# Attention blocks of a network: places of the PSUM bank jobs, whole-image convolution taps, and the rest of the query/key split kept in the bank

### Which function is being tuned?

```python
def attention(x, qkv_w, proj_w, pe_w):
    b, c, h, w = x.shape
    n = h * w
    qkv = conv1x1(x, qkv_w).reshape(b, NUM_HEADS, 2 * KEY_DIM + HEAD_DIM, n)
    q, k, v = jnp.split(qkv, [KEY_DIM, 2 * KEY_DIM], axis=2)
    attn = jax.nn.softmax(jnp.einsum('bhdn,bhdm->bhnm', q, k) * SCALE, axis=-1)
    out = jnp.einsum('bhdj,bhij->bhdi', v, attn).reshape(b, c, h, w)
    out = out + dwconv3x3(v.reshape(b, c, h, w), pe_w)     # 3x3, one filter per channel
    return conv1x1(out, proj_w)
...
for i in range(N_BLOCKS):                                  # 3 layers
    bf = bf + attention(bf, qkv_w[i], proj_w[i], pe_w[i])
    bf = bf + fmffn(bf, fc1_w[i], fc1_b[i], cw[i], fc2_w[i], fc2_b[i])   # fc1, gelu, 4x4 Fourier filter, fc2
```

### What was edited?

The nine convolution taps of an image are done once over the whole image, at places 14, 18, ..., 46, instead of twice over half images (18 instructions). Since the convolution then ends once per image, multiplying a half of the attention output by its inverse sums and adding it to the convolution become two functions; for the first half the addition moves to place 50. The split of queries and keys writes what remains after the first bf16 part back into the PSUM bank and not into an SBUF tile, its second half comes one place after the first (it was two), and the next bank job then waits for all four operations of the split and not for two. Many bank jobs move to head 3, the last place of a chunk.

```diff
-SPLIT_LAG = 2
+SPLIT_LAG = 1
...
-CONV_AT = [[14 + 2 * t for t in range(9)], [1 + 2 * t for t in range(9)]]
+CONV_AT = [14 + 4 * t for t in range(9)]
+ADD_FIRST_AT = 50
...
-QK_AT = [(0, 0), (1, 1)]
-PROJ_AT = [(2, 2), (3, 0)]
+QK_AT = [[(0, 3), (3, 3)], [(0, 3), (2, 3)]]
+PROJ_AT = [[(1, 3), (2, 3)], [(1, 3), (2, 1)]]
...
-V_AT = [[(12, 2), (12, 2)], [(12, 2), (13, 2)]]
-V_T_AT = [[(13, 0), (13, 2)], [(15, 0), (15, 2)]]
+V_AT = [[(12, 2), (12, 3)], [(12, 2), (13, 2)]]
+V_T_AT = [[(13, 1), (13, 3)], [(15, 0), (15, 2)]]
...
-FC1_AT = [[(7, 1), (7, 2), (9, 0), (9, 2), (11, 3), (12, 0)],
+FC1_AT = [[(5, 1), (5, 3), (7, 3), (8, 3), (10, 3), (11, 3)],
           [(7, 0), (7, 1), (10, 0), (10, 3), (11, 0), (11, 2)]]
...
-                    nc.vector.scalar_tensor_tensor(rest[:], bank[:], ROOT_SCALE, parts[:, 0, at], ALU.mult,
+                    nc.vector.scalar_tensor_tensor(bank[:], bank[:], ROOT_SCALE, parts[:, 0, at], ALU.mult,
                                                    ALU.subtract).then_inc(split_step, 1)
                 else:
...
-                    nc.vector.tensor_copy(parts[:, 1, at], rest[:]).then_inc(split_step, 1)
+                    nc.vector.tensor_copy(parts[:, 1, at], bank[:]).then_inc(split_step, 1)
...
-                    nc.vector.tensor_tensor(parts[:, 2, at], rest[:], parts[:, 1, at],
+                    nc.vector.tensor_tensor(parts[:, 2, at], bank[:], parts[:, 1, at],
                                             ALU.subtract).then_inc(split_step, 1)
...
-                nc.vector.tensor_tensor(norm[:, at], pv_ps[:], norm[:, at], ALU.mult).then_inc(norm_step, 1)
-                dve.wait_ge(norm_step, 2 * half + 1)
-
-                dve.wait_ge(conv_taps, 9 * half + 9)
-                nc.vector.tensor_tensor(flat[:, at], flat[:, at], norm[:, at], ALU.add).then_inc(norm_step, 1)
+                nc.vector.tensor_tensor(norm[:, at], pv_ps[:], norm[:, at], ALU.mult).then_inc(norm_step[hf], 1)
+
+            def add_finished(j, hf):
+
+                at = slice(HALF * hf, HALF * hf + HALF)
+                flat = att[:].rearrange("p a b -> p (a b)")
+                dve.wait_ge(norm_step[hf], j + 1)
+                dve.wait_ge(conv_taps, 9 * j + 9)
+                nc.vector.tensor_tensor(flat[:, at], flat[:, at], norm[:, at], ALU.add).then_inc(att_step, 2)
...
-            def conv(j, hf, n):
+            def conv(j, n):
...
-                r0, r1 = max(r0, rows * hf), min(r1, rows * hf + rows)
...
                     if kind == "qk":
-                        pe.wait_ge(split_step, 8 * (j - dj + 2) + (4 * n + 2))
+                        pe.wait_ge(split_step, 8 * (j - dj + 2) + (4 * n + 4))
```

More of the change, by code:

```diff
@@ L729, in bank_jobs @@
         if early:
-            add("qk", n, QK_AT[n])
+            add("qk", n, QK_AT[s][n])
         if prep:
@@ L735, in bank_jobs @@
         if post:
-            add("proj", n, PROJ_AT[n])
+            add("proj", n, PROJ_AT[s][n])
         if prep if n else attn:
@@ L765, in layers @@
     parts = sb(st, "parts", [P, 3, POS], BF16)
-    rest = sb(st, "rest", [P, HALF])
     q_st = [sb(st, f"q_st{u}", [P, HEADS, POS], BF16) for u in range(2)]
@@ L797, in layers @@
     y_buf = [v[:], norm[:], *(t[:].rearrange("p m c -> p (m c)") for t in v_t)]
-    cv2 = rest[:].rearrange("p (t o) -> p t o", t=CT)
+    cv2 = parts[:, 0:2].rearrange("p s n -> p (s n)").bitcast(F32)[:, 0:HALF].rearrange("p (t o) -> p t o", t=CT)
     y_ps = [max_ps[n // 2][:, HALF * (n % 2):HALF * (n % 2) + HALF] for n in range(4)]
@@ L828, in layers @@
     pv_done = sem(st, "pv_done")
-    norm_step = sem(st, "norm_step")
+    norm_step = [sem(st, f"norm_step{h}") for h in range(2)]
+    att_step = sem(st, "att_step")
     conv_taps = sem(st, "conv_taps")
@@ L930, in spread @@
                 sp.wait_ge(inv_out, 16 * half + 16)
-                wait_from(sp, norm_step, 2 * half - 2)
+                wait_from(sp, att_step, 2 * half - 2)
                 for h in range(HEADS):
@@ L967, in _ @@
                 item(first, 0)
-                wait_from(sp, conv_taps, 18 * first)
+                wait_from(sp, conv_taps, 9 * first)
                 sp.dma_start(w_pe[:], io["L1_conv_pe_w"][layer]).then_inc(pe_w_in, 16)
@@ L1258, in finish @@
                 at, half = slice(HALF * hf, HALF * hf + HALF), 2 * j + hf
-                flat = att[:].rearrange("p a b -> p (a b)")
                 dve.wait_ge(pv_done, NT * (half + 1))
                 dve.wait_ge(norm_in[hf], 16 * HEADS * (j + 1))
-                nc.vector.tensor_tensor(norm[:, at], pv_ps[:], norm[:, at], ALU.mult).then_inc(norm_step, 1)
-                dve.wait_ge(norm_step, 2 * half + 1)
-                dve.wait_ge(conv_taps, 9 * half + 9)
-                nc.vector.tensor_tensor(flat[:, at], flat[:, at], norm[:, at], ALU.add).then_inc(norm_step, 1)
+                nc.vector.tensor_tensor(norm[:, at], pv_ps[:], norm[:, at], ALU.mult).then_inc(norm_step[hf], 1)
[5 more added lines that the diff above has]
+                nc.vector.tensor_tensor(flat[:, at], flat[:, at], norm[:, at], ALU.add).then_inc(att_step, 2)
             def maximum(half, odd, unit):
@@ L1290, in invert_sums @@
                 nc.vector.reciprocal(row_inv[:], row_sum[:, odd]).then_inc(inv_ready, 1)
-            def conv(j, hf, n):
-                (dy, dx), rows = offsets[n], SIDE // 2
+            def conv(j, n):
+                dy, dx = offsets[n]
                 (r0, r1), (c0, c1) = rect(dy), rect(dx)
-                r0, r1 = max(r0, rows * hf), min(r1, rows * hf + rows)
                 img = v[:].rearrange("p (a b) -> p a b", b=SIDE)
@@ L1306, in conv @@
                 else:
-                    dve.wait_ge(conv_taps, 18 * j + (9 * hf + n))
+                    dve.wait_ge(conv_taps, 9 * j + n)
                     nc.vector.scalar_tensor_tensor(dst, src, w, dst, ALU.mult, ALU.add).then_inc(conv_taps, 1)
@@ L1317, in read_out @@
                 if kind == "v" and n == 0:
-                    wait_from(dve, conv_taps, 18 * (j + 1))
+                    wait_from(dve, conv_taps, 9 * (j + 1))
                 if kind == "rows":
@@ L1377, in step @@
                             finish(j, 0) if hf else finish(j - 1, 1)
+                            if not hf:
+                                add_finished(j - 1, 1)
+                        if attn and HEADS * c + h == ADD_FIRST_AT:
+                            add_finished(j, 0)
                         for kind, n, piece in jobs[c, h]:
@@ L1381, in step @@
                         before = divmod(HEADS * c + h - SPLIT_LAG, HEADS)
[L1382 to L1385, removed]
+                        if early and before in QK_AT[s]:
+                            split(j, QK_AT[s].index(before), True)
+                        if attn and HEADS * c + h in CONV_AT:
+                            conv(j, CONV_AT.index(HEADS * c + h))
             def leave(r, later):
@@ L1441, in job @@
                     pe.wait_ge(proj_w_in, 16 * (i // N_IMG) + 16)
-                    pe.wait_ge(norm_step, 4 * i + 4)
+                    pe.wait_ge(att_step, 4 * i + 4)
                     last = nc.tensor.matmul(bank[:], w_proj[:], att[:].rearrange("p a b -> p (a b)")[:, at],
@@ L1496, in values @@
                 if m == 0:
-                    wait_from(pe, norm_step, 4 * j + (2 * hf - 1))
+                    wait_from(pe, norm_step[1 - hf], j + hf)
                 pe.wait_ge(prob_ready, 64 * j + HEADS * (c + 1))
```

### What does the profiler show before the change?

How to read it: one execution, slowest core, us unless ns; L and a number is a source line. 1 busy time by engine, 2 the same in 40 slices (tenths; PEclk the granted TensorE clock), 3 DMA queues, 4 the chain that set the end, 5 groups by cost and what they waited for, 6 DMA issues and landing times.

```text
span 4967.4 us, 70526 instructions
## 1 busy us (share of the span) xinstructions
PE 4166.9 (84%) x17522; PEld 1490.6 (30%) x17522; DVE 3831.5 (77%) x4911; ACT 3729.6 (75%) x6655; POOL 2378.3 (48%) x3621
## 2 busy tenths in 40 slices
PE   3898788888888888888888888888888888888887
PEld 1333222332232233223223323322332332233234
DVE  7894387878878887887888788788878878888732
ACT  1221398888888888888888888888888888888842
POOL 6400005436544743754564374456437445643754
PEclk9897799999999999999999999999999999999988
DMA  5324323112121221222112121211312121121135
GB/s 207 144 110 174 92 48 68 30 26 44 27 46 26 35 38 25 48 52 46 27 33 40 24 46 27 40 33 27 71 26 46 27 36 36 25 46 27 21 141 202
DMA packets 128912, 283.50 MB, mean 57 GB/s; under 512 B 31088, under 2 KB 37744, under 8 KB 121712
## 3 DMA queue, kind: packets, MB, share of 16 engines
q1 hardware_dynamic: 128624, 280.95, 23.9%
HBM read 189.76 MB, written 91.10 MB: 57 GB/s over the span
## 4 chain that ended last, share of the span: by engine, by line
PE 31%; issue 22%; DVE 16%; ACT 11%; POOL 7%; DVEq 1%; ACTq 1%; DMA 0%; POOLq 0%; SPq 0%
PE bank L1469 8%; PE pv_ps L1501 7%; DVE neg_max L1270 6%; PE max_ps L1516 5%; ACT max_ps L1203 5%; PE s_ps L1487 4%; ACT prob L1193 4%; PE bank L1451 3%; DVE att L1308 3%; POOL z L1098 2%; POOL z L1046 2%; POOL tmp L1046 1%; ACT hid L1180 1%; DVE hid L1351 1%; POOL hid L1046 1%
## 5 line engine op out<-in xcount | busy, mean ns | idle before, releaser
L1270 DVE TENSOR_REDUCE neg_max<-max_ps 128x1 f32<-128x1024 f32 x1536 | 1865.1, 1217 | 518.0 <-PE max_ps L1516 466.9
L1193 ACT ACTIVATE prob<-s_ps 128x512 f32<-128x512 f32 x3072 | 1757.5, 613 | 539.8 <-PE s_ps L1487 523.7
L1203 ACT ACTIVATE max_ps<-max_ps,neg_max 128x1024 f32<-128x1024 f32 x1536 | 1698.0, 1105 | 81.0 <-DVE neg_max L1270 78.6
L1516 PE MATMUL max_ps<-k_st,q_st 96*128 96x512 bf16 x3072 | 955.2, 393 | 340.9 <-ACT max_ps L1203 320.6
L1487 PE MATMUL s_ps<-q_st,k_st 99*128 99x512 bf16 x3072 | 1173.0, 392 | 79.2 <-ACT prob L1193 59.0
L1501 PE MATMUL pv_ps<-prob,v_t 128*32 128x512 f32 x6144 | 865.6, 637 | 1.0 <-ACT prob L1193 1.0
L1098 POOL TENSOR_TENSOR z<-tmp 128x256 f32<-128x256 f32 x144 | 100.9, 726 | 1480.5 <-DVE tmp L1359 1478.6
L1487 PEld LDWEIGHTS s_ps<-q_st,k_st 99*128 99x128 bf16 x3072 | 298.8, 97 | 1114.7 <-ACT prob L1193 836.2
L1046 POOL TENSOR_TENSOR tmp<-hid 128x512 f32<-128x512 f32 (+1 forms) x288 | 332.6, 1208 | 588.5 <-ACT hid L1180 574.1
L1308 DVE SCALAR_TENSOR_TENSOR att<-v,w_pe,att 128x496 f32<-128x496 f32 (+3 forms) x768 | 593.4, 773 | 0.1
L1469 PE MATMUL bank<-z,w_fc 128*128 128x256 f32 (+3 forms) x2304 | 516.4, 359 | 46.8 <-DVE v L1336 24.8
(11 more groups left out here) (125 smaller groups left out, 3886.0 us busy)
## 6 DMA issues: line engine op xcount, KB each, us to landing
parts_scratch<-parts SPq DMA_DIRECT2D x48, 768.0 KB, 4.5
q_st<-parts_scratch SPq DMA_DIRECT2D x288, 128.0 KB, 6.8
k_st<-parts_scratch SPq DMA_DIRECT2D x288, 128.0 KB, 7.3
xa<-in_x SPq DMA_DIRECT2D x32, 1024.0 KB, 7.9
norm<-inv_scratch SPq DMA_DIRECT2D x384, 64.0 KB, 2.0
x_scratch<-xa SPq DMA_DIRECT2D x16, 1024.0 KB, 4.1
x<-x_scratch SPq DMA_DIRECT2D x12, 1024.0 KB, 5.6
fc_freq_scratch<-fc_f SPq DMA_DIRECT2D x3, 3072.0 KB, 9.8
```

Of the source, the lines that this page charges most:

```text
L1193: nc.scalar.activation(prob[c % 2][:, h, :], s_ps[i % 2][:], ACT.Exp).then_inc(prob_ready, 1)
L1203: nc.scalar.activation(max_ps[unit % 2][:], max_ps[unit % 2][:], ACT.Exp, bias=neg_max[:, odd, unit:unit + 1], accum_out=row_sum[:, odd, u ...
L1270: nc.vector.tensor_reduce(neg_max[:, odd, unit:unit + 1], max_ps[unit % 2][:], op=ALU.max, axis=AX.X, negate=True).then_inc(max_ready, 1)
L1516: last = nc.tensor.matmul(max_ps[unit % 2][:, keys], q_st[at][0:KQ, h, first:first + P], k_st[at][0:KQ, h, keys], start=True, stop=True)
```

### How long did it take before?

| what | value |
| --- | --- |
| time, median of 3 (lowest, highest) | 4969.36 us (4969.27, 4970.97) |
| the profiled execution: its time, its span | 4969.18 us, 4967.4 us |
| busy share: TensorE, VectorE, ScalarE, GpSimd | 84%, 77%, 75%, 48% |
| granted TensorE clock, mean of the core | 0.949 |
| chain of work that ended last, by engine | TensorE 31%, issue 22%, VectorE 16%, ScalarE 11%, GpSimd 7% |
| VectorE copying one bank, 128x512, from PSUM (L1351) | 682 ns each |
| VectorE multiplying one bank into SBUF (L1247) | 692 ns each |

### Faster or slower?

The edit cost 2.7% of the run time.

The changed kernel takes 5105.73 us (median of four runs, 5096.68 to 5113.62) against 4970.16 us for the kernel before beside it: a ratio of 1.0272, 95% interval 1.0258 to 1.0286. It is slower, by 136 us. The profiled execution has a span of 5111.8 us.

What follows compares the result with a forecast made beforehand. No single engine was taken to bound the attention steps, the odd step being nearly full of TensorE. Gains of 0.7% and 0.9% less 0.6% gave 1.0% of 4170 us, about 45 us, to 4922 us, between 4850 and 4980.

Steps and rivals of the forecast that it cites:

- The bank taken until the whole split is done: Odd step, fc2 following its second split by one place: a cost of 1 us a pair of 174 us, 0.6%.
- VectorE's saved work reaches the maxima: Attention steps: of VectorE's saved 2.6 us perhaps 0.8 us an image reaches TensorE's 218 us of waits through ScalarE, 0.9%.
- less to do: VectorE in the attention steps: taps and the split's last operation together save 2.6 us of 71 us.
- the tap: Convolution on VectorE: one whole-image tap takes about 1.3 us against two of 0.77, saving 2 us an image.
- the split's last operation: VectorE: 0.7 us from PSUM against 1.1 from SBUF, saving 0.6 us an image after what the cast may lose.
- Half of the waits for the read-outs of fc1 and v: TensorE's waits of 24.4 and 19.5 us in 3000 us, 1.5%: half was expected to go, 0.7%.
- The rival that was named: Long taps between maxima and the longer-held bank delay maxima and TensorE, net 1 us an image, 5015 us; slower given 0.15.

### Why was the prediction wrong?

It forecast 4922 us, a gain of 1.0%; the kernel took 5105.7 us, a loss of 2.7%. (1.0% of the 4170 us of attention steps is 42 us, which would give about 4928; that slip decides nothing.)

The main cause of the outcome: TensorE waits for its one PSUM bank in the odd step, where it has about 82 us of work in 90 us. That step grew by 6.1 us, of 174 for a pair of one even and one odd step (medians over the steady loop: 89.86 to 95.95 us), while the even step hardly moved (84.27 to 84.88). Two things hold the bank longer. The split of queries and keys keeps it through all four of its operations with the next job close behind: with the rest put back into SBUF alone the changed kernel took 5027.2 us, 79 us less. And the whole-image taps, with the addition moved along with them, stand ahead of read-outs: put alone into the kernel before, they made it 1.97% slower (5059.6 us). By the lengths of the chunks of the odd step, the first four chunks, where the split stands, grew by 1.7 us, and the chunks with the taps by 3.0 us at full clock; a lower clock of TensorE in one of these, told below, makes another 1.6 us.

- *The bank taken until the whole split is done, priced at 1 us a pair.* This term was mis-sized: it measured 79 us over 24 pairs of steps, 3.3 us a pair, of which an estimated 0.9 us comes through the clock. Only fc2 behind the second split was priced, and it waited 2.33 us, not 1. The projection waits too, 1.4 us in every step. A maximum of 1.2 us stands between the halves of the second split, so the bank was taken for 3.9 us there. The cost also belongs to the places: in the kernel before, with its old places, keeping the rest in the bank was 0.37% faster.
- *VectorE's saved work reaches the maxima and gives back 0.8 us an image.* This step failed in its direction. VectorE did get less to do (busy 3752.5 us against 3831.5, 1.6 us an image where 2.6 were forecast; the tap took 1.26 to 1.34 us as forecast, the split's last operation 691 ns as forecast). But the saving did not reach the waits for ScalarE, as the step had it: with the whole-image taps alone TensorE waited 222.1 us for ScalarE in 3000, and 218.0 before. VectorE is no bound in the odd step: in that kernel it is idle for 1.28 us just before the read-out that then comes late. What counts there is how soon it empties the bank after TensorE has filled it. A tap of 1.24 us ahead of fc1's read-out, where one of 0.73 us stood behind it, gave TensorE a wait of 1.12 us at that job. At the read-out of the inverse sums a tap stood ahead before too, and its length alone raised the wait from 0.53 to 1.02 us. With the taps alone the odd step was 3.1 us longer in the median and the kernel 89 us slower, 1.9 us an image.
- *Half of the waits for the read-outs of fc1 and v, 43.9 us in 3000, goes through the new places.* It did not. With the new places alone these waits were 27.2 and 18.7 us, 45.9 together; with the whole-image taps alone 69.5, and in the changed kernel 55.4. The new places alone made the kernel 0.27% faster: the odd step won 2.2 us and the even step lost 2.1 us, where, among others, fc1's second read-out now stands behind the split of the row maxima and the next job waits 1.36 us for it.
- *The rival that was named (taps of 1.3 us between two maxima, the bank held longer, 1 us an image, 5015 us)* named both parts that cost, at about a third of the size: the kernel lost 2.8 us an image. It had the delay come through the maxima; the traces show it at the read-outs of the bank.

The parts don't add: alone the taps give +1.97%, the rest in the bank -0.37% and the new places -0.27%, together 1.3%, and the change gives 2.72%. The rest in the bank and the new places, each a small gain alone, cost 1.38% together. With places and rest both changed, the taps' share is about 46 us by the medians (5105.7 against 5059.9 us) and 67 us by the ratios; the four runs of the kernel without the taps lie 50 us apart, so this size is rough.

One part of the loss is TensorE's clock. In chunk 7 of the odd step, the four places from 28 to 31, the granted clock was 0.80 of full speed in the changed kernel, so part of it ran at 1.2 GHz and not at 2.4, and the chunk took 8.60 us; in the kernel before it was 1.00, with 6.53 us. Windows over that chunk, the changed kernel first, then the kernel before, then a step of the changed kernel with the rest in SBUF:

```profile
2350.16:2358.76 8.60, 7.58 (x26) 2.44 (x25) 5.01 (x7) 4.36 (x9) 0.00 (x0) 0.80 0.12 33
```

```profile
2291.15:2297.68 6.53, 6.00 (x26) 2.21 (x25) 5.19 (x8) 4.36 (x9) 0.00 (x0) 1.00 0.16 43
```

```profile
2301.29:2308.31 7.02, 6.00 (x26) 2.22 (x25) 5.02 (x7) 4.37 (x10) 0.00 (x0) 1.00 0.12 40
```

The same 26 products took 7.58 us instead of 6.00. Ahead of the slow stretch TensorE had stood three times, 1.00, 0.71 and 1.02 us; in the kernel before the same three waits were 0.48, 0.71 and 0.53 us. In the 19 odd steps from the tenth step on, the lower clock came in chunk 7 in all 19 with all of the change, in 8 with its rest back in SBUF, in 9 with the taps alone, and in 5 with the taps and the rest in the bank at the old places. In the four kernels with half-image taps it came in 2, 1, 0 and 0. So it goes with the longer taps and the longer waits that they make, and it is worth an estimated 34 us of the change (1.6 us in 17 of 19 of the 24 odd steps), and 22 us of the 79 that the rest in SBUF gave back (11 of 19). The same three waits, to 0.05 us, also stood ahead of chunks that kept the full clock, with the taps alone for one; what decides between the two cases stays open. The mean granted clock of a whole kernel tells little of this: with the new places alone it was 0.931, nearly that of the changed kernel (0.932), and that kernel was 0.27% faster than the one before with its 0.949.

The Trainium skill says in "TensorE: Matmul & The Clock Gate", section "A second HAM failure mode: psum-queue depth-cycling", that short pauses of TensorE between groups of matmuls can make its clock swing between half and full rate. The trace agrees as far as the lower clock comes behind three waits of at most 1.02 us; that the same waits often did not bring it shows that they are not enough.

### What carries over to other kernels?

Where one buffer is shared by jobs in a fixed order, count for each job the time from its last write to the end of the last read, with all that the reading engine has ahead of it, and compare it with the distance to the next job; the reader's busy share says little. Look at the long work that the reader has ahead of a read-out: half as many taps, with 1.4 us an image less of work for VectorE, cost 2% here, because a longer tap, and in some places one that had stood behind the read-out, now came first. Whether the whole-image taps behind the read-outs would have been a gain was not tried. And test parts that look harmless alone together: two small gains made a loss of 1.4%.

### What did the runs show of the hardware?

The last operation of the split, 128x512 with a bf16 operand and a bf16 output, took 691 to 693 ns in all 96 cases of each of two kernels with its first operand in PSUM, and 691 to 1562 ns (median 1106) in the 96 cases of the kernel before, with that operand in SBUF. The trace of the kernel before shows what goes with the longer times: in the 17 cases in which GpSimd was idle during the operation it took 691 to 694 ns, and in the 79 in which GpSimd was busy for more than half of it 691 to 1562 (median 1214). So PSUM is no faster than an undisturbed SBUF here; it escapes what comes with a busy GpSimd. The cast of the rest goes the other way when GpSimd is idle: from SBUF it took 416 to 427 ns in 16 cases without GpSimd and 416 to 772 ns (median 507) in all 96, and from PSUM 681 to 692 ns in the changed kernel. The Trainium skill states in "VectorE: DVE Perf Modes", section "Why PSUM operands drop a tier", that an operand in PSUM costs VectorE a tier of speed against SBUF, and that a float32 one keeps it at its basic rate; the shortest casts agree, 416 against 681 ns.
